# Low parts of the output projection, first normalised chunk, row loads and two preparation rounds in another order

### What is the reference?

```python
h = layernorm(x) * (1 + ca) + sa
q_c = rmsnorm(h @ wq_down.T);  kv_c = rmsnorm(h @ wkv_down.T)
q = concat(q_c @ wq_up.T, rope(q_c @ wq_rope.T))       # 16 heads, 128 + 64
k, v = from kv_c @ wkv_up.T, with rope(h @ wk_rope.T) shared by the heads
x = x + ga * (softmax(causal(q @ k.T * scale)) @ v) @ wo.T
h = layernorm(x) * (1 + cb) + sb
x = x + gb * ((silu(h @ gate.T) * (h @ up.T)) @ down.T)  # 704 hidden, integer weights
```

### What was edited?

Four things are moved. The eight low parts that DVE made one by one inside attention slots (four of `WVO`, four of the odd output groups of chunk 0) follow the last shift of the attention. In the last stage chunk 0's projection goes token tile by token tile, and DVE adds, measures and normalises chunk 0 ahead of the low parts of the gate, up and down weights; ACT takes its square root first as well. GpSimd loads the input rows of chunk 0 alone, SP those of the other three. In the preparation, two rope rounds instead of three come before the feed-forward transposes and two behind; the transposed feed-forward weights lie in `WMOD`'s place instead of `hT`'s, so the waits for their store go; and each part of `WVO` waits for its own two banks only.

```diff
@@ LastStage.scalar
+        root(0)
         e.wait_ge(self.weights_landed, 32)
         for n in range(2):
             e.activation(self.WTH[:, PART[n]], self.WTF[:, PART[n]], ACT.Copy).then_inc(self.w_high, 1)
-        root(0)
-        e.wait_ge(self.down_landed, 16)
-        e.activation(self.WDH[:, :, :], self.WDF[:, :, :], ACT.Copy).then_inc(self.w_high, 1)
...
             e.activation(self.hH[:, :, :], self.hF[:, :, :], ACT.Copy).then_inc(self.h_high, 1)
+            if c == 0:
+                e.wait_ge(self.down_landed, 16)
+                e.activation(self.WDH[:, :, :], self.WDF[:, :, :], ACT.Copy).then_inc(self.w_high, 1)
@@ LastStage.vector
-            if c == 0:
-                e.wait_ge(self.rows_landed, 16 * NC)
+            if c <= 1:
+                e.wait_ge(self.rows_landed[c], 16 * (NC - 1 if c else 1))
...
+        add_and_measure(0)
+        norm_tokens(0)
         for n in range(2):
             e.wait_ge(self.w_high, n + 1)
             v.tensor_tensor(self.WTL[:, PART[n]], ...).then_inc(self.w_low, 1)
-        add_and_measure(0)
-        norm_tokens(0)
-        e.wait_ge(self.w_high, 3)
-        v.tensor_tensor(self.WDL[:, :, :], ...).then_inc(self.w_low, 1)
         for c in range(NC):
             if c + 1 < NC:
                 add_and_measure(c + 1)
+            if c == 0:
+                e.wait_ge(self.w_high, 3)
+                v.tensor_tensor(self.WDL[:, :, :], ...).then_inc(self.w_low, 1)
@@ LastStage.project_first
-        for g in range(PAIRS):
...
-            for b in range(CB):
+        for b in range(CB):
+            for g in range(PAIRS):
+                if b == 0 and g % G == 0:
...
                 last = self.project_pair(self.ps[:, 2 + b, 0:D], 0, b, g)
-                if g == PAIRS - 1 and b % 2:
-                    last.then_inc(self.projected, 1)
+            if b % 2:
+                last.then_inc(self.projected, 1)
@@ preparation
-            FTh = hT[:, :, :].rearrange("p a b -> p (a b)")
+            FTh = WMOD[:, :, :].rearrange("p a n -> p (a n)")
...
-... ("ROUND", "R" * (GH - 1)), ("FFN", "A" * 9), ("ROUND2", "R"), ...
+... ("ROUND", "R" * (GH // 2)), ("FFN", "A" * 9), ("ROUND2", "R" * (GH // 2)), ...
@@ preparation, ScalarE
+                    for k in range(6, 9):
+                        turned_weights(k)
                     root_of_squares(1)
                     copy_without_rope(e, 2, ps[:, j_round(2) % 8, :])
-                    for k in range(6, 9):
-                        turned_weights(k)
-                    e.wait_ge(ffn_stored, 32)
                     turned_outputs(0)
@@ preparation, TensorE
-                    wait_emptied(e, j_wot(H // 2 - 1))
-                    wait_emptied(e, j_wot(H // 2 - 2))
                     for k in range(PAIRS // 2):
+                        wait_emptied(e, j_wot(2 * k))
+                        wait_emptied(e, j_wot(2 * k + 1))
@@ attention, SyncE, at its end
+                    load_rows(e, range(1, NC))
                     load_down(e)
@@ attention, GpSimd, at its end
-                        load_rows(e)
+                        load_rows(e, [0])
                         load_gate_up(e)
@@ attention, VectorE
-                        if n in LOWS:
-                            final.low_odd(e, *LOWS[n])
-                        if n in WVO_LOWS:
-                            final.low_wvo(e, WVO_LOWS[n])
+                        if n == LAST_SHIFT:
+                            for k in range(PAIRS // 2):
+                                final.low_wvo(e, k)
+                            for g in range(1, NG, 2):
+                                for k in range(G):
+                                    final.low_odd(e, g, k)
```

More of the change, by code:

```diff
@@ L325, in vector @@
             v.tensor_tensor(self.WTL[:, PART[n]], self.WTF[:, PART[n]], self.WTH[:, PART[n]].bitcast(F32), ALU.subtract).then_inc(self.w_low, 1)
-        add_and_measure(0)
-        norm_tokens(0)
-        e.wait_ge(self.w_high, 3)
-        v.tensor_tensor(self.WDL[:, :, :], self.WDF[:, :, :], self.WDH[:, :, :].bitcast(F32), ALU.subtract).then_inc(self.w_low, 1)
         for c in range(NC):
@@ L332, in vector @@
                 add_and_measure(c + 1)
+            if c == 0:
+                e.wait_ge(self.w_high, 3)
+                v.tensor_tensor(self.WDL[:, :, :], self.WDF[:, :, :], self.WDH[:, :, :].bitcast(F32), ALU.subtract).then_inc(self.w_low, 1)
             for hb in range(HB):
@@ L360, in project_first @@
         e.wait_ge(self.wvo_low, PAIRS // 2)
-        for g in range(PAIRS):
[L362 to L367, removed]
-            for b in range(CB):
+        for b in range(CB):
+            for g in range(PAIRS):
+                if b == 0 and g % G == 0:
+                    k = g // G
+                    if k % 2:
+                        e.wait_ge(self.out_low_odd, G * (k // 2 + 1))
+                    else:
+                        e.wait_ge(self.out_low, self.BY_POOL.index((0, k)) + 1)
                 last = self.project_pair(self.ps[:, 2 + b, 0:D], 0, b, g)
-                if g == PAIRS - 1 and b % 2:
-                    last.then_inc(self.projected, 1)
+            if b % 2:
+                last.then_inc(self.projected, 1)
     def tensor(self, e):
@@ L514, in build @@
         outputs_landed = [[sem(f"outputs_landed_{c}_{g}") for g in range(NG)] for c in range(NC)]
-        weights_landed, down_landed, rows_landed = sem("weights_landed"), sem("down_landed"), sem("rows_landed")
+        weights_landed, down_landed, rows_landed = sem("weights_landed"), sem("down_landed"), [sem("rows_landed_0"), sem("rows_landed_1")]
         def load_outputs(e, c, g):
@@ L520, in load_outputs, with load_rows @@
                         o_d[G * g:G * g + G, :, cols].rearrange("g p n -> p g n")).then_inc(outputs_landed[c][g], 16)
-        def load_rows(e):
+        def load_rows(e, chunks):
             xv = x.rearrange("a (t p) d -> p (a t) d", p=P)
-            for c in range(NC):
-                e.dma_start(X2[:, CB * c:CB * c + CB, :], xv[:, CB * CHUNKS[c]:CB * CHUNKS[c] + CB, :]).then_inc(rows_landed, 16)
+            for c in chunks:
+                e.dma_start(X2[:, CB * c:CB * c + CB, :], xv[:, CB * CHUNKS[c]:CB * CHUNKS[c] + CB, :]).then_inc(rows_landed[c > 0], 16)
         def load_gate_up(e):
@@ L647, in build @@
             groups = (("WD", "A"), ("ZT", "A" * DH), ("MOD", "V"), ("ZT1", "A" * DH), ("PROJ", "A" * (TT // 4)), ("ZT2", "A" * NC), ("MOD2", "V"),
-                      ("ABS", "VV"), ("ROPE", "VV"), ("PROJ2", "A" * (TT // 4)), ("QK", "V" * NC), ("ROUND", "R" * (GH - 1)), ("FFN", "A" * 9),
-                      ("ROUND2", "R"), ("WOT", "AV" * (H // 8)), ("QK2", "V" * NC), ("WOT2", "AV" * (H // 8)), ("WVO", "VA" * (PAIRS // 4)))
+                      ("ABS", "VV"), ("ROPE", "VV"), ("PROJ2", "A" * (TT // 4)), ("QK", "V" * NC), ("ROUND", "R" * (GH // 2)), ("FFN", "A" * 9),
+                      ("ROUND2", "R" * (GH // 2)), ("WOT", "AV" * (H // 8)), ("QK2", "V" * NC), ("WOT2", "AV" * (H // 8)), ("WVO", "VA" * (PAIRS // 4)))
             jobs, first_job = "", {}
@@ L672, in j_round @@
             def j_round(r):
-                return j_halved("ROUND", r, GH - 1)
+                return j_halved("ROUND", r, GH // 2)
             def j_wot(k):
@@ L1203, in _ @@
                     wait_emptied(e, J_ROPE + 1)
-                    for r in range(GH - 1):
+                    for r in range(GH // 2):
                         project_round(r)
@@ L1219, in _ @@
                         last.then_inc(filled, 1)
-                    project_round(GH - 1)
+                    for r in range(GH // 2, GH):
+                        project_round(r)
                     for s in wo_scaled:
@@ L1300, in build @@
             HIGHS = {OUTPUTS_AT + 4 * g: g for g in range(NG)}
-            LOWS = {OUTPUTS_AT + 4 * g + 4 + 2 * k: (g, k) for g in range(1, NG, 2) for k in range(G)}
-            WVO_LOWS = {WVO_AT + 3 + 3 * k: k for k in range(PAIRS // 2)}
+            LAST_SHIFT = WEIGH[-1] - 1
             EVEN_LOWS = {WEIGH[FIRST[TAIL]] + g // 2: g for g in range(0, NG, 2)}
```

### What did one profiled run look like?

How to read it: one execution, slowest core, us unless ns; L and a number is a source line. 1 busy time by engine, 2 the same in 40 slices (tenths; PEclk the granted TensorE clock), 3 DMA queues, 4 the chain that set the end, 5 groups by cost and what they waited for, 6 DMA issues and landing times.

```text
span 1071.0 us, 16612 instructions
## 1 busy us (share of the span) xinstructions
PE 1015.8 (95%) x5550; PEld 662.0 (62%) x5550; DVE 855.2 (80%) x1337; ACT 765.9 (72%) x1227; POOL 789.1 (74%) x451
## 2 busy tenths in 40 slices
PE   5969999999999999999999999999999898799998
PEld 5957655565555655555455555555555445778887
DVE  5768998898899898989899989898889893454343
ACT  3567888787887897887788888888888665352342
POOL 2242597989799989979999999999999766340400
PEclk9899999999999999999999999999999899899999
DMA  9552102211212121212011111121412015620000
GB/s 273 188 200 60 45 21 61 60 50 35 62 50 66 49 57 36 75 46 63 20 59 35 60 31 55 49 59 38 143 50 57 21 30 179 211 79 21 20 18 23
DMA packets 81748, 73.77 MB, mean 69 GB/s; under 512 B 21472, under 2 KB 70112, under 8 KB 81408
## 3 DMA queue, kind: packets, MB, share of 16 engines
q1 hardware_dynamic: 78720, 65.11, 19.9%
q0 software_dynamic: 1824, 5.78, 1.5%
q10 hardware_dynamic: 1120, 1.84, 0.5%
HBM read 40.58 MB, written 15.07 MB: 52 GB/s over the span
## 4 chain that ended last, share of the span: by engine, by line
PE 67%; POOL 9%; issue 6%; DVE 5%; ACT 3%; DMA 3%; SPq 0%; POOLq 0%; DVEq 0%; ACTq 0%
PE ps L1455 28%; PE ps L1492 18%; POOL acc L1686 6%; PE ps L413 5%; PE ps L1442 3%; PE ps L356 3%; PE ps L433 3%; PE ps L1482 2%; PE ps L1471 2%; DMA wt_lo_first<-ffn_scratch 1%; DVE ring L1544 1%; PE ps L1508 1%; PE ps L1457 1%; DVE top L1560 1%; DVE act_lo L321 1%
## 5 line engine op out<-in xcount | busy, mean ns | idle before, releaser
L1686 POOL TENSOR_TENSOR acc<-acc,ring 128x1024 f32<-128x1024 f32 x203 | 487.4, 2401 | 28.7 <-ACT ring L1631 10.3
L1631 ACT ACTIVATE ring<-ring 128x1024 f32<-128x1024 f32 x272 | 288.0, 1062 | 81.5 <-DVE ring L1544 80.2
L1544 DVE TENSOR_TENSOR ring<-ring,ps 128x1024 f32<-128x1024 f32 x272 | 325.1, 1206 | 4.8 <-PE ps L1482 1.2
L1626 ACT ACTIVATE ring<-ps 128x512 f32<-128x512 f32 x544 | 296.0, 596 | 29.9 <-DVE top L1560 16.6
L1560 DVE TENSOR_TENSOR top<-ps,top 128x512 f32<-128x512 f32 x420 | 278.9, 685 | 38.6 <-PE ps L1455 26.6
L1492 PE MATMUL ps<-ring,KN 128*64 128x512 f32 x1088 | 267.6, 611 | 3.1 <-ACT Osb L1637 3.1
L1455 PE MATMUL ps<-QH,k_hi 128*128 128x512 f32 x544 | 239.3, 440 | 8.7 <-ACT ring L1626 7.5
L1455 PE MATMUL ps<-QL,k_hi 128*128 128x512 f32 x544 | 214.3, 394 | 0.0
L1455 PE MATMUL ps<-QH,k_lo 128*128 128x512 f32 x544 | 213.0, 392 | 0.0
L1455 PEld LDWEIGHTS ps<-QH,k_hi 128*128 128x128 f32 x544 | 102.5, 188 | 130.9 <-issue 79.9
L1492 PEld LDWEIGHTS ps<-ring,KN 128*64 128x64 f32 x1088 | 65.6, 137 | 114.8 <-issue 96.6
(11 more groups left out here) (195 smaller groups left out, 1276.9 us busy)
## 6 DMA issues: line engine op xcount, KB each, us to landing
XW<-XS SPq DMA_DIRECT2D x128, 64.0 KB, 1.9
Qf<-RS SPq DMA_DIRECT2D x128, 64.0 KB, 2.0
o_scratch<-Osb SPq DMA_DIRECT2D x32, 256.0 KB, 2.2
RB<-r_scratch SPq DMA_DIRECT2D x62, 128.0 KB, 2.9
outputs_first<-o_scratch SPq DMA_DIRECT2D x12, 512.0 KB, 7.5
RT<-in_rope_q_dram SPq DMA_DIRECT2D x15, 256.0 KB, 3.2
QS<-qt_scratch SPq DMA_DIRECT2D x14, 256.0 KB, 3.1
X<-in_L_attn_x_dram SPq DMA_DIRECT2D x4, 512.0 KB, 9.2
```

The source lines that it names most:

```text
L1544: v.tensor_tensor(piece, piece, ps[:, MB:MB + 2, :], ALU.subtract).then_inc(shifted, 1)
L1626: e.activation(ring[:, PLACE[n], o, :], ps[:, bank_of("score", n, o), :], ACT.Copy).then_inc(copied, 1)
L1631: e.activation(piece, piece, ACT.Exp, scale=SCALE).then_inc(probs_ready, 1)
L1686: e.tensor_tensor(a, before, ring[:, PLACE[m], :, :], ALU.add).then_inc(probs_summed, 1)
```

### How fast was the old version?

| what | value |
|---|---|
| time, median of 3 (lowest to highest) | 1073.81 us (1073.09 to 1074.95) |
| profiled execution: its time; its span | 1072.77 us; 1071.0 us |
| busy share: PE, DVE, ACT, POOL | 95%, 80%, 72%, 74% |
| first matmul of the attention | at 78.85 us |
| first matmul of the last stage | at 902.51 us |
| busy from 850 to 886 us: DVE, PE (of 36.00 us) | 35.29 us, 31.89 us |
| last shift of the attention (L1544) ends | at 894.88 us |
| granted clock of PE, 902 to 916, 916 to 930, 930 to 945 us | 1.00, 0.74, 0.90 |
| 96 projection matmuls (L356) of a later chunk; 8 transposes (L394) of the last one | 11.71 us; 0.87 us |
| share of the chain that ended last: PE, POOL, issue, DVE | 67%, 9%, 6%, 5% |

### What happened to the run time?

Faster: a run takes 1.4% less time than it did.

The changed kernel takes 1058.24 us (median of four runs, 1057.75 to 1058.95), the one before 1073.45 us in the same comparison: a ratio of 0.9861, with an interval of 0.984 to 0.9882, or some 15 us less.

| stage (us), from the profiled executions | before | after | difference |
|---|---|---|---|
| start to the first matmul of the attention | 78.85 | 77.68 | -1.17 |
| to the first matmul of the last stage | 823.66 | 812.54 | -11.12 |
| to the first gate/up matmul | 34.25 | 24.43 | -9.82 |
| to the end | 134.21 | 141.31 | +7.10 |

A forecast was written before the change was run, and what follows sets the result against it. Three places were to decide: the last stage's start (10.2 us), full DVE in the attention (3) and WVO's products (2); less 1.5 for loads, 13.7 us in sum. Forecast 1060 us, range 1053 to 1067.

The forecast's parts named there:

- the low parts on VectorE: Attention, 850 to 886 us: eight low parts come to 4.8 us of a full DVE; moving them was counted as 3 us.
- each low part takes some 0.6 us of it: Attention: size taken for one low part on DVE, 4.8 us for eight.
- DVE is full from 850 to 886 us: Attention: DVE busy 35.29 of 36.00 us, PE at 31.89 us there, so 3 us counted.
- The start of the last stage: Before the transposes: DVE adds once tiles are projected, PE's idle time all but vanishes; 7.7 + 1.1 + 1.4 = 10.2 us.
- What was to come off: First activation: ACT and DVE wait for loads behind SP's 1.5 MB of rows, PE two hidden blocks ahead; 1.5 us charged.
- the strongest way to a slower time: After PE's second hidden block: late rows, down weights and last stores idle PE some 17 us, giving 1076 us; slower 0.04.
- The preparation: WVO's products waited 2.36 us for the last bank, until 78.55 us; half can go early, 2 us counted.

### Why was the prediction right on the time and wrong on its parts?

The forecast was 1060 us, the sum of four terms; measured were 1058.24 us. Two terms were badly sized, in opposite directions, and their errors cancel: that the time came out so near is luck in that part.

**The main cause: the low parts on VectorE.** Eight subtractions stood inside the attention's slots, and moving them behind its last step, with nothing else changed, took the kernel from 1073.0 to 1063.69 us, 9.3 of the change's 15 us; the attention fell from 823.66 to 812.41 us. The forecast gave this 3 us. The step that failed was "each low part takes some 0.6 us of it": the 0.59 us came from the chain of waits, which shows the piece of an instruction that lies on the chain, not the instruction; the chain went on with 1.59 us under "issue". The instruction itself took 2.26 us, and all eight 15.2 us, because six of them waited for a GpSimd addition that was running and ended some 0.55 us after its end. Put back into the slots in the changed kernel they cost 7.3 us (1065.57 us); there, with the second input taken from PSUM instead of SBUF (which leaves the low parts themselves out), each took 0.68 us at most and the kernel 1057.89 us. The Trainium skill says in "SBUF — State Buffer", section "Who interferes with whom", that a VectorE instruction with two SBUF inputs contends with a GpSimd instruction that reads SBUF, and that one with at most one SBUF input, outside the 2-port modes, does not. The traces agree: 2.86 us beside GpSimd's additions with two SBUF inputs, 0.68 us with one.

**"DVE is full from 850 to 886 us" was read wrongly too.** The 35.29 us of 36.00 held the waits: the five low parts there took 9.3 us, of which 3.4 were work (five at 0.68). The forecast's bound, that PE with 31.89 us would limit the gain to 3 us, was drawn from a stretch that those waits had lengthened; the attention got 11 us shorter.

**The start of the last stage was right.** The forecast had 7.7 us of idle PE and 2.5 us of low clock vanish up to gate/up, 10.2 us; this stage went from 34.25 to 24.43 us, 9.8 us less. The mechanism held as well: the sum and the norm follow the projection, the wait before the transposes fell from 7.70 to 0.24 us, and the granted clock stayed at 1.00 where it had been 0.74.

**What was to come off was too small.** The forecast charged 1.5 us because the rows now go ahead of the down weights and the last stores on SP's queue. From gate/up to the end the kernel got 7.1 us longer. The second of the last stores landed 11.9 us after its issue, behind the third chunk's 2.1 MB, which were issued just ahead of it, a load that the forecast didn't count. These loads stood ahead of the stores in the kernel before too, and there the two took 9.3 us to land (median) instead of 12.3; so the rows may account for some 3 us, which wasn't run by itself. Before, that did no harm, because gate/up began 22 us later and the stores were issued only some 13 us later. GpSimd's product for that store had also become 2 us longer (3.29 against 1.26 us), beside VectorE's low parts of gate and up. VectorE's first product waits for the store; PE stood for 4.65 us, and its next 12 matmuls took 5.2 us at the lower clock instead of 2.7. The forecast named this wait as the strongest way to a slower time, and priced it by PE's two blocks of lead, which were used up. With the two stores issued ahead of the third chunk's loads the wait is 0.2 us, the rest takes 134.39 instead of 141.31 us, and the kernel 1053.24 us. So most of the last stage's gain was given back: with its new order undone alone the kernel took 1060.92 us and the last stage the same time (165.90 against 165.74 us); once the stores go first, undoing the order costs 7.7 us (1060.98 against 1053.24).

**The preparation stays open.** Forecast were 2 us, up to the end of the last query stores; the profiled runs show 1.2 (78.85 to 77.68 us). The last of those stores was issued at 73.99 us before and at 74.09 after, and none took over 2.9 us to land, so they end no sooner; it is the last copy of `WVO` that ends 1.2 us sooner. The 2.36 us that the forecast read as a wait for the last bank stand in the profile as "issue", which names no bank, and its 78.55 us are the end of that copy; the products end at 77.81. And the same code began its attention between 77.68 and 80.24 us in the profiled runs of the variants that have it, so no gain there is shown; it wasn't run by itself.

The last stage as a whole went from 168.46 to 165.74 us. Since the variant with the old order takes as long, these 2.7 us can't be put down to the order; the smaller row load on GpSimd's queue is a likely cause: with it and the old order ScalarE has the gate/up weights 9.7 us after the first projection, before 13.6. It wasn't run by itself.

### What carries over to other kernels?

A short VectorE instruction with two SBUF inputs can cost, beside long GpSimd instructions, what is left of theirs (here up to 2.86 us for 0.68 us of work), or hold GpSimd up in turn; compare the same instruction's duration with and without GpSimd busy before sizing it, and move it to where GpSimd rests, or take one input from PSUM where the data lie there. Price an instruction by its row in the timeline, never by its piece in the chain of waits. When an order wins time in front of a point, look up every other wait that ends at that point, the stores that free a buffer too, and issue those ahead of large loads that nobody needs yet.

### What did the runs show of the hardware that had not been expected?

VectorE's wait for GpSimd is shown as busy time, not as idle time with a releaser: 0.68 us of work stands as up to 2.86 us. GpSimd's waits look the same: its 128x512 product of 1.26 us took 3.29 us beside two long VectorE subtractions, and an addition of some 2.4 us took 2.95 us when it began together with a subtraction of 0.64 us (2.38 us with the subtraction's second input from PSUM). The eight low parts with one PSUM input added only 0.7 us to the attention (813.24 against 812.54 us) although they were 5.4 us of work on an engine that had seemed full. And the two 256 KB stores issued behind 2.1 MB of loads on the same queue landed in 12.3 us (median), ahead of them in 6.0.
